# Reordering the start-up of a 32-graph network kernel: loads ahead of compares, W1 transposed ahead of the first S

## What was changed

The start-up part of every engine gets another order; the steady slots and the end are untouched. SyncE issues W1 right behind the first adjacency matrix, then W2, then the rest, and the loads of graphs 2 and 3 come ahead of its first wait for a compare (v_h 3); the load of x of graph 0 moves to ScalarE's queue. TensorE transposes W1 (into banks 4 and 5) ahead of S of graph 0, and G after it into the same banks; beta is spread ahead of gamma; S of graph 1 goes between the two halves of R of graph 0. Ahead of the first transposes TensorE gets 16 products of the identity with itself, and 8 more ahead of W1's transposes; their results are not used. VectorE, ScalarE and GpSimd are reordered to match.

```diff
--- before.py
+++ after.py
@@ -162,7 +162,7 @@
         R_BANK, V_BANK = (0, 1), (0, 7)
         S_BANK, U_BANK, Z_BANK = (2, 3), 1, 6
         Y_BANK, A_BANK, W_BANK = 5, 4, 7
-        G_BANK, W1_BANK, B_BANK = (4, 5), (6, 7), 0
+        G_BANK, W1_BANK, B_BANK = (4, 5), (4, 5), 6
         GAMMA_BANK, BETA_BANK, B1_BANK, FIRST_HT_BANK = 6, 7, 1, 0
         gamma_b, beta_b = ps[:, GAMMA_BANK], ps[:, BETA_BANK]
         psHT = ps[:, FIRST_HT_BANK, 0:C].bitcast(BF16)
@@ -291,21 +291,20 @@
 
             load_adj(0, 0)
             load_wd(0, 0)
+            sp.dma_start(W1n, W1.rearrange("(t p) d -> p t d", p=P)).then_inc(s_w1, 16)
             sp.dma_start(W2n, W2.rearrange("(t p) d -> p t d", p=P)).then_inc(s_w2, 16)
-            load_x(0, 0)
             load_adj(1, 1)
-            sp.dma_start(W1n, W1.rearrange("(t p) d -> p t d", p=P)).then_inc(s_w1, 16)
             load_wd(1, 1)
             load_x(1, 1)
             load_adj(2, 2)
+            load_x(2, 2)
             load_wd(2, 2)
             load_rest()
-            sp.wait_ge(v_h, 3)
-            turn_h(2, 0)
-            load_x(2, 2)
             load_adj(3, 3)
             load_wd(3, 3)
             load_x(3, 3)
+            sp.wait_ge(v_h, 3)
+            turn_h(2, 0)
             sp.wait_ge(v_h, 4)
             turn_h(3, 1)
             sp.wait_ge(v_h, 1)
@@ -440,24 +439,24 @@
             low_be(0, 0, 0)
             low_hb(0, 0, 0)
             low_x(0, 0, 0)
+            high_wc(1, 1, 1)
             power_scalars(0, 0, 0)
+            invert_counts(1, 1)
+            low_be(1, 1, 1)
+            high_wc(2, 2, 0)
+            low_hb(1, 1, 1)
             mask_dn(0, 0, 0)
-            high_wc(1, 1, 1)
-            invert_counts(1, 1)
             low_x(1, 1, 1)
-            low_be(1, 1, 1)
-            low_hb(1, 1, 1)
-            high_wc(2, 2, 0)
+            power_scalars(1, 1, 1)
+            invert_counts(2, 0)
+            low_be(2, 2, 0)
             low_x(2, 2, 0)
-            invert_counts(2, 0)
-            power_scalars(1, 1, 1)
+            low_hb(2, 2, 0)
+            mask_dn(1, 1, 1)
             v_scale(0, 0)
-            mask_dn(1, 1, 1)
-            low_be(2, 2, 0)
-            low_hb(2, 2, 0)
+            low_hw(0, 0)
             high_wc(3, 3, 1)
             invert_counts(3, 1)
-            low_hw(0, 0)
             low_w()
             run_slots(pool, slot, 1, LG - 1)
             v_scale(LG, LJ2)
@@ -482,6 +481,9 @@
 
                 for q, vec in ((1, gamma), (2, beta), (0, b1)):
                     nc.scalar.dma_start(rows[:, q], vec.rearrange("(o h) -> o h", o=1)).then_inc(s_rows, 16)
+
+            def load_first_x():
+                nc.scalar.dma_start(x_t[:, 0], x[0].rearrange("(t p) c -> p t c", p=P)).then_inc(s_x[0], 16)
 
             def widen_first_h(g):
 
@@ -611,36 +613,37 @@
                     norm_y(t, k, k % 2)
 
             load_rows()
+            load_first_x()
             widen_first_h(0)
             scale_hb(0, 0, 0)
+            high_x(0, 0, 0)
+            w1_high()
+            high_s(0, 0)
             copy_b1()
-            high_x(0, 0, 0)
-            high_s(0, 0)
+            widen_first_h(1)
+            high_u(0, 0)
+            high_x(1, 1, 1)
+            scale_hb(1, 1, 1)
             g_high()
-            widen_first_h(1)
-            high_x(1, 1, 1)
-            high_u(0, 0)
-            w1_high()
-            copy_bw()
-            scale_hb(1, 1, 1)
+            high_s(1, 1)
+            relu(0, 0, 1)
             high_x(2, 2, 0)
+            relu(0, 0, 0)
             widen_h(2, 2, 0)
-            relu(0, 0, 1)
-            relu(0, 0, 0)
-            high_s(1, 1)
-            scale_hb(2, 2, 0)
             high_v(0, 0, 0)
             high_v(0, 0, 1)
             high_u(1, 1)
-            widen_h(3, 3, 1)
+            scale_hb(2, 2, 0)
+            w_high()
+            copy_bw()
             high_x(3, 3, 1)
-            scale_hb(3, 3, 1)
-            w_high()
+            high_s(2, 2)
             act.wait_ge(v_w, 1)
             nc.scalar.copy(hwhi[:, 0], hw[:, 0]).then_inc(a_w, 1)
+            widen_h(3, 3, 1)
             relu(1, 1, 1)
             relu(1, 1, 0)
-            high_s(2, 2)
+            scale_hb(3, 3, 1)
             high_v(1, 1, 0)
             high_v(1, 1, 1)
             high_u(2, 0)
@@ -886,43 +889,45 @@
                     stats_v1(t + 1, (k + 1) % 2)
 
             clear_h(0, 0, 0)
-            products(Gn, gamma_b, g_sum, 1)
+            products(Gn, gamma_b, g_sum, 2)
+            clear_h(1, 1, 1)
+            dve.wait_ge(a_s, 1)
+            scalars(0, 0)
+            low_s(0, 0)
+            w1_low()
             centre_g()
-            clear_h(1, 1, 1)
-            products(Bn, beta_b, b_sum, 2)
-            low_s(0, 0)
-            scalars(0, 0)
-            spread_b()
-            g_low()
             low_u(0, 0)
             clear_h(2, 2, 0)
-            w1_low()
+            products(Bn, beta_b, b_sum, 1)
             one_diagonal(0, 0)
             dve.wait_ge(b1_in, 1)
             bias_z(0, 0, 0, 1)
-            clear_h(3, 3, 1)
+            spread_b()
+            dve.wait_ge(a_s, 2)
+            scalars(1, 1)
             bias_z(0, 0, 0, 0)
-            stats_v1(0, 0)
+            g_low()
+            low_s(1, 1)
             dve.wait_ge(a_relu0, 1)
             stats_v0(0, 0)
-            low_s(1, 1)
-            scalars(1, 1)
+            split_v(0, 0, 0)
+            split_v(0, 0, 1)
+            stats_v1(0, 0)
+            low_u(1, 1)
+            clear_h(3, 3, 1)
             dve.wait_ge(v_bnv0, 1)
             dve.wait_ge(v_bnv1, 1)
             aggregate_v(0, 0)
-            split_v(0, 0, 0)
-            split_v(0, 0, 1)
             one_diagonal(1, 1)
-            low_u(1, 1)
+            dve.wait_ge(bw_in, 1)
+            bias_hw(0, 0)
             dve.wait_ge(s_wb, 3 * 16)
             sum_xb(0, 0, 0)
-            dve.wait_ge(bw_in, 1)
-            bias_hw(0, 0)
             bias_z(1, 1, 1, 1)
+            low_s(2, 2)
+            one_diagonal(2, 2)
             bias_z(1, 1, 1, 0)
             stats_v1(1, 1)
-            one_diagonal(2, 2)
-            low_s(2, 2)
             run_slots(dve, slot, 1, LG - 1)
             split_z(LG - 2, LJ2)
             dve.wait_ge(a_relu0, LG + 1)
@@ -1043,6 +1048,11 @@
             def wait_constants():
                 pe.wait_ge(s_id, 11)
 
+            def first_products(n):
+
+                for _ in range(n):
+                    nc.tensor.matmul(ps[:, W1_BANK[0], 0:P], ident_bf[:], ident_bf[:], start=True, stop=True)
+
             def turn_first_h(g):
 
                 pe.wait_ge(v_h, g + 1)
@@ -1066,6 +1076,7 @@
             def transpose_g():
 
                 pe.wait_ge(g_c, 2)
+                pe.wait_ge(w1_lo, 1)
                 for h in range(HT_):
                     for o in range(DT):
                         q = (h % 2) * D + o * P
@@ -1186,38 +1197,38 @@
                     form_s(t + 1, (k + 1) % 4, (k + 1) % 2)
 
             pe.wait_ge(s_id, 11)
+            first_products(16)
             turn_first_h(0)
             pe.wait_ge(s_rows, 3 * 16)
+            spread_row(2, BETA_BANK)
             spread_row(1, GAMMA_BANK)
-            spread_row(2, BETA_BANK)
+            first_products(8)
+            transpose_w1()
+            form_s(0, 0, 0)
             spread_row(0, B1_BANK)
-            form_s(0, 0, 0)
-            transpose_g()
             pe.wait_ge(a_ht, 1)
             turn_first_h(1)
             pe.wait_ge(b1_in, 1)
             form_u(0, 0, 0)
+            transpose_g()
+            form_r(0, 0, 1)
+            form_s(1, 1, 1)
+            pe.wait_ge(a_ht, 2)
+            form_r(0, 0, 0)
             pe.wait_ge(gb_n, 2)
-            transpose_w1()
-            pe.wait_ge(a_ht, 2)
+            turn_v(0, 0)
             spread_beta()
-            pe.wait_ge(w1_lo, 1)
-            form_r(0, 0, 1)
-            pe.wait_ge(bw_in, 1)
-            form_r(0, 0, 0)
-            form_s(1, 1, 1)
-            turn_v(0, 0)
             form_u(1, 1, 1)
             pe.wait_ge(gg_lo, 1)
             form_w(0, 0)
+            form_s(2, 2, 0)
             form_r(1, 1, 1)
             form_r(1, 1, 0)
-            form_s(2, 2, 0)
             form_y(0, 0, 0)
             turn_v(1, 1)
             form_u(2, 2, 0)
+            form_s(3, 3, 1)
             form_w(1, 1)
-            form_s(3, 3, 1)
 
             def idle_products(n):
```

## What the kernel has to compute

```python
# layer 0: hypergraph convolutions, H = (adj != 0), w = first row of adj
Dn = 1 / einsum('nce,ne->nc', H, w);   Be = 1 / H.sum(axis=1)
conv(h, W, b) = Dn * (H @ (Be * (H^T @ (h @ W^T)))) + b
h = relu(conv(x, W1, b1))                       # 512 wide
h = (h - mean) * rsqrt(var + 1e-5) * gamma + beta
x = layernorm(x + conv(h, W2, b2) + x)
# layer 1: A = max(H, I), d = rsqrt(row sums of A)
x = layernorm(x + tanh((d * A * d) @ (x @ W) + b))
```

## The kernel as it stood

| | before |
|---|---|
| median of three runs | 446.1 us (445.47 to 446.21) |
| profiled execution: time / span | 446.33 us / 444.5 us |
| granted TensorE clock, mean | 0.993 |
| PE busy | 423.2 us (95% of the span) |
| DVE busy | 412.7 us (93%) |
| POOL busy | 373.1 us (84%) |
| ACT busy | 326.6 us (73%) |
| chain that ended last | PE 86%, DVE 8%, ACT 2% |

### Its profile

The page is one execution under the profiler, slowest core; times in us unless marked ns, Lnnn a source line. Parts: engine busy times, 40 slices in busy tenths (PEclk is TensorE's granted clock), DMA queues, the critical chain, the costliest instruction groups (busy, mean ns, idle before and its releaser), DMA issues.

```text
span 444.5 us, 9721 instructions
## 1 busy us (share of the span) xinstructions
PE 423.2 (95%) x3130; PEld 401.0 (90%) x3130; DVE 412.7 (93%) x1087; ACT 326.6 (73%) x705; POOL 373.1 (84%) x708
## 2 busy tenths in 40 slices
PE   6779999999999999999999999999999999999982
PEld 2768999999999999999999999999999999999981
DVE  3668999999999999999999999999999999999986
ACT  3565776788787877887778778877887788775733
POOL 3665678998999999999899999999999989996643
PEclk9989999999999999999999999999999999999998
DMA  7231222321223333312233333222333432100002
GB/s 225 60 96 49 61 61 59 85 50 43 70 70 83 83 83 83 83 50 53 63 83 83 83 83 83 51 56 59 83 83 83 100 89 54 29 19 24 28 21 94
DMA packets 61262, 31.05 MB, mean 70 GB/s; under 512 B 35379, under 2 KB 60979, under 8 KB 61238
## 3 DMA queue, kind: packets, MB, share of 16 engines
q1 hardware_dynamic: 60944, 30.49, 26.9%
q10 hardware_dynamic: 294, 0.27, 0.2%
HBM read 18.42 MB, written 8.39 MB: 60 GB/s over the span
## 4 chain that ended last, share of the span: by engine, by line
PE 86%; DVE 8%; ACT 2%; DMA 1%; issue 1%; POOL 1%; SPq 0%; POOLq 0%; DVEq 0%
PE ps L1035 78%; PE ps L1146 6%; DMA adj_t<-in_adj_dram 1%; PE ps L1056 1%; DVE z L747 1%; PE ps L1163 1%; DVE Hb L720 1%; DVE xdlo L830 1%; DVE vlo L788 1%; DVE y L776 1%; PE ps L1072 0%; DVE a_pre L823 0%; DVE zlo L769 0%; DVE Slo L752 0%; SPq L261 0%
## 5 line engine op out<-in xcount | busy, mean ns | idle before, releaser
L395 POOL TENSOR_TENSOR hwlo<-hw,hwhi 128x512 fp32r<-128x512 f32 x31 | 46.6, 1502 | 14.2 <-ACT hwhi L585 12.1
L521 ACT ACTIVATE v<-z 128x512 f32<-128x512 f32 x64 | 40.5, 633 | 19.6 <-DVE z L747 19.6
L747 DVE SCALAR_TENSOR_TENSOR z<-ps,Dn,b_b 128x512 f32<-128x512 f32 x64 | 47.9, 748 | 7.2 <-PE ps L1035 2.0
L399 POOL TENSOR_TENSOR xlo<-x_t,xhi 128x512 fp32r<-128x512 f32 x32 | 42.5, 1328 | 6.5 <-ACT xhi L536 6.5
L360 POOL TENSOR_TENSOR res<-x,th 128x512 f32<-128x512 f32 x31 | 40.6, 1309 | 5.5 <-ACT th L557 5.5
L1035 PE MATMUL ps<-W1hi,uhi 128*128 128x512 f32 x128 | 40.0, 393 | 2.4 <-DVE W1lo L691 2.4
L575 ACT ACTIVATE x<-y,nb_y,rs_y 128x256 f32<-128x256 f32 x60 | 32.8, 594 | 11.8 <-POOL nb_y L350 11.7
L788 DVE TENSOR_TENSOR vlo<-ps,vhi 128x512 fp32r<-128x512 f32 x64 | 40.6, 674 | 0.1
L1035 PE MATMUL ps<-Ghi,vhi 128*128 128x256 f32 x248 | 39.6, 282 | 0.8 <-DVE vlo L788 0.8
L1035 PE MATMUL ps<-W1lo,uhi 128*128 128x512 f32 x128 | 39.9, 393 | 0.0
L1035 PE MATMUL ps<-W1hi,ulo 128*128 128x512 f32 x128 | 39.8, 392 | 0.0
(11 more groups left out here) (179 smaller groups left out, 1525.1 us busy)
## 6 DMA issues: line engine op xcount, KB each, us to landing
adj_t<-in_adj_dram SPq DMA_DIRECT2D x32, 256.0 KB, 2.9
x_t<-in_x_dram SPq DMA_DIRECT2D x32, 256.0 KB, 3.1
out_dram<-out_t SPq DMA_DIRECT2D x30, 256.0 KB, 2.4
wd_t<-in_adj_dram SPq DMA_DIRECT2D x64, 1.0 KB, 2.4
z<-in_L_gnn_W_dram SPq DMA_DIRECT2D x2, 512.0 KB, 5.9
HTb<-Hb SPq DMA_TRANSPOSE x30, 3.1
Wn<-in_L_gnn_W_dram SPq DMA_DIRECT2D x1, 256.0 KB, 3.8
b_b<-in_L_gnn_b_dram SPq DMA_DIRECT2D x1, 128.0 KB, 3.5
```

Of the source, the lines that this page charges most:

```text
L395: nc.gpsimd.tensor_tensor(hwlo[:, j2], hw[:, j2], hwhi[:, j2].bitcast(F32), ALU.subtract).then_inc(g_w, 1)
L399: nc.gpsimd.tensor_tensor(xlo[:, j2], x_t[:, j], xhi[:, j2].bitcast(F32), ALU.subtract).then_inc(g_x, 1)
L521: nc.scalar.activation(v[:, j2, half], z[:, j2, half], ACT.Relu).then_inc((a_relu0, a_relu1)[half], 1)
L747: nc.vector.scalar_tensor_tensor(z[:, j2, half], ps[:, R_BANK[half], 0:DH], Dn[:, j, half:half + 1], b1_b[:], ALU.mult, ALU.add).then_inc( ...
```

## A guess before measuring

TensorE, busy for 95% of the span, was taken to set the pace, so only its early waits count: 2.0 + 2.5 + 0.6 - 0.3 = 4.8 us, and 446.1 - 4.8 = 441.3 us, range 438.8 to 444.6 us.

## On the chip

The edit saved 1.1% of the run time.

| | before | after |
|---|---|---|
| median | 445.79 us (445.43 to 446.21) | 440.2 us (439.89 to 443.24) |
| profiled execution: time / span | 446.33 / 444.5 us | 443.24 / 441.4 us |
| granted TensorE clock, mean | 0.993 | 0.995 |

The ratio is 0.9886, with a 95% interval of 0.9847 to 0.9925: about 5.1 us faster (3.3 to 6.8 us). The forecast was 441.3 us. The profiled execution of the changed kernel is at the upper edge of its times; why is seen in the first experiment.

The account below looks back on a forecast made before the run.

Parts of the forecast that it names:

- The first wait stays: TensorE's first wait, 4.3 us for the first compare, was to stay, since the same load opens the program.
- W1 ahead of S wins 2.0 us: Start of TensorE: the 2.4 us wait for W1lo goes, leaving only u's split ahead of the first R; 2.0 us won.
- The wait for v falls by 2.5 us: TensorE's 3.0 us wait for v mostly goes, with adj 3 loaded early and its compare behind the biases; 2.5 us.
- The reason given for it: Claim: adj 3, loaded after graph 2's transposing DMA, lands at 23.9 us; its 1.49 us VectorE compare precedes the first half's bias.
- The clock gives back 0.6 us: TensorE ran at 0.84 and 0.82 of its clock after the waits, losing 1.7 us; a third, 0.6 us, counted as won.
- The small products cost 0.3 us: The 24 small products on TensorE fall into waits, but some delay the first transposes: 0.3 us lost.
- A late W1 or the mask of graph 0 could cost more than is won: Late W1 holds the first S, graph 0's mask waits for graph 1's counts: at 6 us cost, 447.3 us; slower 0.09.

Follow-up runs that it names:

- the first experiment: The changed kernel run again with no edit: 440.36 us (440.22 to 440.51), ratio 0.9878.

## Looking back

### Why the prediction was right, and where its sum was not

**The main cause of the 5.1 us is that W1 is transposed and split ahead of the first S, in a start-up whose other engines are ordered to match.** With W1 put back behind u of graph 0, and all else as in the change, the kernel took 446.4 us instead of 440.4 us, more than the kernel before (445.3 us beside it). That run overstates W1's own part: G shares W1's banks and is held back with it, so that R began 2.9 us later than even in the kernel before. The other way round, the new order of ScalarE, GpSimd and the compare of graph 3 without an early W1 gained nothing (447.2 us against 445.6 us). What W1 ahead of S gives in the otherwise old order was not run. The loads of graphs 2 and 3 ahead of the first wait of SyncE are worth 1.2 to 1.4 us of the gain (with them late: 441.8 us). The parts do not add up, since a long wait of TensorE that is left can cost twice: once its length, and once the lower clock behind it.

Point by point, with the typical execution of the changed kernel (440.51 us) against the profiled one of the kernel before (446.33 us), by when TensorE began a stage:

| stage | before | after | earlier by |
|---|---|---|---|
| R of graph 0 | 19.81 us | 17.41 us | 2.4 us |
| transposes of v | 26.80 us | 23.02 us | 3.8 us |
| hw = v G | 30.68 us | 25.88 us | 4.8 us |
| Y of graph 0 | 37.74 us | 32.53 us | 5.2 us |
| Z of graph 0 | 49.15 us | 43.33 us | 5.8 us |

- *The first wait stays.* Right in effect: the first transposes began at 3.92 us instead of 4.29 us, and the 16 products (1.7 us) fill the time in front of them.
- *W1 ahead of S wins 2.0 us.* Right. The wait of 2.4 us for W1lo is gone, and two of 0.3 us, ahead of u and of G's transposes, have come: 1.7 us. R began 2.4 us earlier, of which 0.6 us are the small product for beta, which now comes after R.
- *The wait for v falls by 2.5 us, by the early load of adj 3 and the compare behind the biases.* The wait fell by 1.4 us only (3.0 to 1.6 us). From R's last product to the transposes of v it went from 4.1 to 1.8 us, so this path did shorten by about what was forecast; but S of graph 1, 1.0 us of work that stood there and covered a part of it, now goes between the halves of R. This the sum left out. With the path shortened in the old order, where S of graph 1 stays behind R, the wait was 0.5 us. What is left in the changed kernel is the bias (0.75 us) and the relu (0.63 us) between the two products.
- *The reason given for it* held in part. In the kernel before, the compare of graph 3 moved alone did take the wait for v from 3.0 to 1.7 us, but what was left there came from ScalarE, where x of graph 2, landed at 22.9 us, is cast ahead of both relus. In the changed kernel the place of the compare no longer counts: back in its old place it gave 440.55 us, no different, as it took 0.42 us there instead of 1.49 us. Its length in the kernel before came from GpSimd's subtraction for the late x of graph 2, which ran beside it. So the late load counted mostly through x of graph 2; with the loads late in the changed kernel, ScalarE waited 2.1 us for it and TensorE 3.3 us for v. And the compare moved alone made the kernel before worse (448.3 us instead of 445.6 us), because the transposing DMA of graph 3 follows the compare, ScalarE widens graph 3 ahead of the cast of hw, and TensorE then waited 3.2 us for hwlo. The wait was handed on. With ScalarE and GpSimd reordered too, it still took 447.2 us: waits of 1.5 us ahead of u of graph 1 and of 1.7 and 1.1 us for vlo had taken its place.
- *The clock gives back 0.6 us.* The direction was right, the size much too small. The waits of TensorE up to 50 us went from 10.8 to 4.7 us, and the 24 products take 2.6 us of that, which leaves 3.5 us. The spans differ by 5.9 us, so about 2.3 us come from shorter work: u of graph 1 took 1.59 us instead of 2.52 us, hw 2.92 instead of 3.34 us, the spread rows 4.76 instead of 5.41 us and G's transposes 1.09 instead of 1.70 us, while W1's transposes, now ahead of the short spacing, took 0.7 us more. Of this, 1.35 us (u of graph 1 and hw) is in the stretch that the prediction looked at (25 to 35 us); about half of the rest lies in the first 18 us, where the short spacing came at 12.4 us instead of 14.7 us. This part is not the change's alone: in another execution of the same changed kernel the short spacing came at 20.9 us, and it took 2.7 us longer.
- *The small products cost 0.3 us.* Without them the changed kernel took 439.7 to 442.2 us, and its interval holds the changed kernel: by the two intervals, neither a cost of up to about 1 us nor a gain of up to about 2 us is ruled out. In the typical trace the 8 ahead of W1's transposes take 0.8 us, while the 16 stand where TensorE would wait for the first compare. In the order before, the 24 cost about 1.5 us.
- *A late W1 or the mask of graph 0 could cost more than is won.* Neither did: W1's transposes began at 8.99 us with no wait, and the first bias, at 19.94 us, stood behind other work of VectorE and not behind the mask, which was ready at 18.5 us.

So the total, 4.8 us forecast and 5.1 us measured by the ratio (5.8 us between these two traces, 5.9 us between their spans), came out near in part by luck. By the spans, the clock term was too small by about 1.7 us, and two things were not in the sum: 0.9 us of smaller waits that went (0.8 us for vlo ahead of hw of graph 1 became 0.2 us for v, and 0.3 us ahead of u of graph 1), and the first transposes that began 0.4 us earlier. Against these stand a v term too large by 1.1 us, a W1 term too large by 0.3 us, and the small products, dearer by 0.5 us than forecast.

### What to carry to other kernels

In a start-up where five in-order engines feed each other, a wait is removed only if the whole order behind it moves too: moved alone, one instruction handed its wait to the next consumer and made the kernel 2.8 us slower. Bring weight preparation that everything needs in front of the first data-dependent stage of TensorE while the engine has little else, and ask of each early load which engine's queue it stands at the head of, not only which compare reads it. Before a wait is priced as gone, look whether the new order still has work to cover it. Price a wait of TensorE at its length plus the slower products behind it, where the granted clock falls after waits of that length.

### What the runs showed of the hardware

After the start, waits of TensorE of 2.8 to 3.7 us were followed within a few microseconds by a granted clock of 0.50 (the 1.2 GHz level; 0.50 to 0.66 in windows that hold the edges too) for some 2 to 4 us, in every kernel that had one; waits of 1.5 to 1.9 us were not. In between it goes both ways: after a wait of 2.5 us for W1lo the clock fell in the changed kernel with W1 moved back (0.51 from 21 to 24 us), and after one of the same length it did not in the kernel before with the unused products, nor after 2.4 us in the kernel before, where R ran at the 2.4 GHz level at once.

A compare on VectorE (128x512, fp32 to bf16) that met a 128x512 subtraction on GpSimd ended about 0.3 us after it and took 0.7 to 1.5 us, against 0.41 to 0.43 us for the others, in all ten traces.

At the start the spacing of the products shows the lower level (256 columns every 0.21 us, as in the stretches with 0.50), while the granted clock of the same stretch is given as 1.00; there the spacing is to be believed. The short spacing came near 14.7 us in the kernel before, and in two executions of one changed kernel at 12.4 and 20.9 us although TensorE had worked almost without a wait from 2.2 us on: 2.7 us of the total time hang on that. The Trainium skill, "TensorE: Matmul & The Clock Gate", section "What's actually happening", says that the number of products at the low rate differs from run to run of one kernel. By that rule the two levels of this kernel's time need no cause in the program; the two traces agree with it in kind (12.4 and 20.9 us), and what sets the moment no run here shows.
